# Layer 2 attention: VectorE adds the probabilities of eight key chunks, TensorE sums the added tile once and the other five chunks as before

## The chip, the cores and the metric

The program runs on one core of a Trainium2 chip. TensorE multiplies matrices from SBUF into PSUM, VectorE, ScalarE and GpSimd work on tiles, SyncE starts DMAs. The time is the device time of one execution in microseconds; a run counts with its slowest core, which here is the only one.

## The reference, cut to what matters

Four layers of a gated cross-attention network, one after the other. The change lies in the attention of the third (layer 2): 8 batch elements, 16 heads of 64, 100 latents as queries, and as keys the 1444 context rows and the 100 latents.

```python
def _L2_xattn_ref(x, latents, mask, ...):          # x: context (8, 1444, 128)
    xn = layernorm(x); ln = layernorm(latents)
    q = ln @ Wq
    kv = concatenate([xn @ Wkv, ln @ Wkv])         # 1544 keys
    sim = rmsnorm(q) * rmsnorm(k)                  # (b, 16, 100, 1544)
    attn = softmax(where(mask, sim, -max), axis=-1)
    out = attn @ v
    return out @ Wout + bout
```

The softmax needs, for each head and query, the sum of the exponentials over all 1544 keys.

## The kernel before, in words

The keys of a batch element `b` are cut into 13 chunks `c`: eleven of 121 rows (`CK`), one of 113 and the 100 latents. Keys lie on partitions; a row of the tile of scores `S_all[:, c, :]` holds 16 heads by 100 queries, 1600 float32. `S_all` is the front of the tile that the profile calls `arena`. Each batch element goes through two passes.

First pass, 13 chunks: TensorE projects the keys (`late,xkT`) and takes the scores (`qeff,xkT`); ScalarE squares the projections and scales scores; VectorE sums squares (L2336), scales a share of the scores (L2476) and keeps the running maximum over chunks in the tile `M` (L2489, L2491), 121 partitions by 1600.

Then `M` is turned, reduced to one shift for each head and query, and spread to all partitions as `mB`. From there on `M` is free until the first pass of the next batch element.

Second pass, again 13 chunks, a chain over three engines:

- VectorE subtracts `mB` from a whole chunk (L2525; chunk 0 in two halves, L2521) and counts `a2_scores_shifted` up.
- ScalarE takes the exponential in place (L1624; chunk 0 L1617) and counts `a2_probs_ready` up.
- TensorE waits for that count and runs two things on the chunk: four matmuls of 400 columns that weigh the context rows with the probabilities, and sixteen matmuls of 100 columns with a block of `ones` as weights, one for each head, which add the column sums of the chunk into a PSUM region beside it. In the rows these are `arena,ctxk`, `arena,ctxT` or `arena,early` (three tiles take turns as the context of a batch element) and `arena,ones`. In the trace each float32 matmul is two records, so `x8` is four matmuls and `x32` is sixteen.

Between the chunks each engine has other work at fixed places. VectorE prepares the context of batch element `b + 2`: `centre` after chunk 2 (L2025 to L2027), `variance` after chunk 4 (L2032, which waits for ScalarE's squares), `scale` after chunk 6 (L2038). After chunk 6 it sums the squares of the next queries (L2336 from `xn`), after 7 it takes the output of the element before (L2400), and after 9 it normalises the next queries (L2350). GpSimd inverts norms (L1783), and then multiplies and adds the gain and bias on the context of `b + 2` (L1768, L1770), 128 partitions by 1536. TensorE turns values after chunk 1, projects the output after 4, turns the next queries after 9 and carries them after 11 (`xnT,late`); that last step waits for a copy that ScalarE makes behind its last exponential. Batch elements 6 and 7 have no context to prepare.

When TensorE has ended chunk 12 it signals `a2_keys_used`. VectorE (L2551) and ScalarE (L1636) wait for it, copy the results out of PSUM, and the first pass of the next element goes on. The order on each engine is that of the program text; `link` makes VectorE wait for its own instruction to end.

Of the kernel before, what the change touches and what calls it, by code (L numbers as in the profile page):

```python
# [13 lines left out]
ALU = mybir.AluOpType  # L14
# [3 lines left out]
B, T, D = 8, 100, 128  # L18
H = 16
S2 = 1444  # L20
NCH = 12
CK = 121
# [13 lines left out]
GROUP = 4 * T  # L36
# [29 lines left out]
def flamingo(nc, A, out):  # L66
    ctx = ExitStack()
    with ctx:
# [5 lines left out]
        def sem(name):  # L74
            if name not in sems:
                sems[name] = ctx.enter_context(nc.semaphore(name))
            return sems[name]
# [16 lines left out]
        ones = sb("ones", [128, 128])  # L94
# [26 lines left out]
        M = sb("M", [128, 4 * GROUP])  # L121
        arena = sb("arena", [128, 13 * 1600])

        psum = ctx.enter_context(nc.psum_tensor("psum", [128, 8, BANK], F32))
# [98 lines left out]
        S_all, _ = carve(0, [128, 13, 4 * GROUP])  # L223
# [158 lines left out]
        ROOTS2 = ((0, B - 1), (B - 1, B), (0, 4), (4, B))  # L382
        TURNED_BY = ("dve",) * 5 + ("act", "dve", "act")
        SUMS = 1
        VALUES_TURNED, PROJECTED, QUERIES_TURNED, CARRIED = 1, 4, 9, 11
        VALUES_COPIED = 3
        TERNARY, SCALED = B - 2, 8
# [331 lines left out]
        def _(pe):  # L719
            def mm(o, l, r, start=True, stop=True, **k):  # L720
                return pe.matmul(o, l, r, start=start, stop=stop, skip_group_check=True, **k)  # L721
# [362 lines left out]
                filled(m)  # L1084


            g = LATE1
            turn_context(0, 0)
            pe.wait_ge(sem("late_by_dve"), STEP["late_normalised"])
# [15 lines left out]
            for k in range(3):  # L1105
                m = slot_gate(g, k, bank(6, D, BANK)[:, k * g.slots:(k + 1) * g.slots])
# [10 lines left out]
            for b in range(B):  # L1117
                for c in range(13):
                    if c < NCH:
                        norms(b, c + 1)  # L1120
                    if c == 0:
                        pe.wait_ge(ring.emptied["act"], ring.emptied_count("carried", b, 1))
                    for half in range(2):
                        s = fill("score", b, 2 * c + half)
                        if b > 0 and c == 0 and s == 2:
                            pe.wait_ge(sem("a2_contexts_copied_by_dve"), b)
                        for i in range(2):
                            j = 2 * half + i
                            m = mm(bank(2 * s + i, rows[c], GROUP), columns2(c), qeff[:, 4 * j:4 * j + 4, :])
                        filled(m)  # L1130
                    if c == SUMS and b > 0:
                        add_totals(b - 1)

                if b > 0:
                    project_values(b - 1)
                if b + 1 < B:
                    turn_context(b + 1, 0)
                for half in range(2):
                    pe.wait_ge(sem("a2_column_max"), 2 * b + half + 1)
                    s = fill("turn", b, half)  # L1140
                    for k in range(8):
                        h = 8 * half + k
                        m = pe.transpose(bank(2 * s + k // 4, T, BANK)[:, (k % 4) * CK:(k % 4 + 1) * CK],
                                         M[0:CK, h * T:(h + 1) * T], ident[0:CK, 0:CK])
                    filled(m)
                if b + 1 < B:
                    turn_context(b + 1, 1)
                pe.wait_ge(sem("a2_max_ready"), b + 1)
                s = fill("row", b, 0)
                filled(pe.transpose(bank(2 * s, 16, T), stat[0:T, 0, 0:16], ident[0:T, 0:T]))  # L1150
                if b + 1 < B:
                    project_queries(b + 1)
                for half in range(2):
                    pe.wait_ge(sem("a2_shift_ready"), 2 * b + half + 1)
                    s = fill("shift", b, half)
                    for i in range(2):
                        j = 2 * half + i
                        m = mm(bank(2 * s + i, 128, GROUP), ones[0:16, :], M[0:16, j * GROUP:(j + 1) * GROUP])
                    filled(m)
                if b + 1 < B:  # L1160
                    norms(b + 1, 0)

                for c in range(13):
                    r = rows[c]
                    if c == 0:

                        pe.wait_ge(ring.emptied["act"], ring.emptied_count("shift", b, 1))
                    else:
                        pe.wait_ge(sem("a2_probs_ready"), b * 14 + c + 2)
                    for j in range(4):  # L1170
                        if c == 0 and j % 2 == 0:
                            pe.wait_ge(sem("a2_probs_ready"), b * 14 + j // 2 + 1)
                        if c == 0 and j == 2 and b > 0:
                            pe.wait_ge(sem("a2_values_divided"), b)
                        m = mm(bank(4 + j, D, GROUP), chunk(b, c), S_all[0:r, c, j * GROUP:(j + 1) * GROUP],
                               start=c == 0, stop=c == 12)

                    for h in range(H):
                        at = 32 * (h % 4)
                        m = mm(psum[at:at + 32, 4 + h // 4, GROUP:GROUP + T], ones[0:r, 0:32],  # L1180
                               S_all[0:r, c, h * T:(h + 1) * T], start=False, stop=c == 12)
                    if c == 12:
                        m.then_inc(sem("a2_keys_used"), 1)
                    if c == VALUES_TURNED and b > 0:
                        turn_values(b - 1)
                    if c == PROJECTED and b > 0:
                        project_output(b - 1)
                    if c == SCALED and b == TERNARY:
                        pe.wait_ge(sem("stages_by_dve"), STEP["ternary_sums"])
                        s = fill("ternary", b, 0)  # L1190
                        filled(mm(bank(2 * s, 128, 2), ones[:, :], small[:, 16:18]))
                    if c == QUERIES_TURNED and b + 1 < B:
                        turn_queries(b + 1)
                    if c == CARRIED and b + 1 < B:
                        carry_queries(b + 1)
# [23 lines left out]
            for f in range(4):  # L1219
                m = mm(bank(3, 1, D), W["f2lnb"][:, f:f + 1], W["f2proj"][:, f, :], start=f == 0, stop=f == 3)  # L1220
# [9 lines left out]
            for bb in range(B):  # L1230
# [3 lines left out]
                for f in range(4):  # L1234
                    m = pe.transpose(bank(bb % 2, 128, BANK)[:, f * T:(f + 1) * T],
                                     ternary_hidden(bb)[:, f * 128:(f + 1) * 128], ident[0:T, 0:T])
# [3 lines left out]
                for f in range(4):  # L1240
                    m = mm(o, big2[:, (bb % 2) * 400 + f * T:(bb % 2) * 400 + (f + 1) * T], scaled_proj[:, f, :],
                           start=False, stop=f == 3)
# [4 lines left out]
            for bb in range(B):  # L1247
                if bb == 4:
                    pe.wait_ge(sem("stages_by_act"), STEP["q3T_ready"])
                    for half in range(2):  # L1250
                        m = mm(bank(half, D, HALF), W["k3T"][:, :], q3T[:, half * HALF:(half + 1) * HALF])
# [591 lines left out]
        def _(dve):  # L1843
            own = [0]

            def link(i):

                own[0] += 1
                i.then_inc(sem("dve_step"), 1)
                dve.wait_ge(sem("dve_step"), own[0])  # L1850
# [546 lines left out]
            def take_output(b):  # L2397
# [2 lines left out]
                dve.tensor_copy(attended2[:, b * D:(b + 1) * D], bank(2 * ring.slot_of("out", b, 0), T, D)  # L2400
                                ).then_inc(ring.emptied["dve"], 1)

            def take_shares(b):
                dve.wait_ge(ring.full, ring.full_count("sum", b, 0))
                link(dve.reciprocal(shares2[:, :], bank(2 * ring.slot_of("sum", b, 0), T, H)))
                dve.sem_inc(ring.emptied["dve"], 1)
# [60 lines left out]
            for b in range(B):  # L2467
                for c in range(13):
                    r = rows[c]
# [53 lines left out]
                for c in range(1, 13):  # L2523
                    r = rows[c]
                    dve.tensor_tensor(S_all[0:r, c, :], S_all[0:r, c, :], mB[0:r, :], ALU.subtract  # L2525
                                      ).then_inc(sem("a2_scores_shifted"), 1)
                    if c == 1 and b + 1 < B:
                        sum_key_squares(b + 1, 0)
                    if c == 2 and b == TERNARY:
                        sum_ternary()  # L2530
                    if b + 2 < B:
                        if c == CENTRE:
                            centre(b + 2)
                        if c == VARIANCE:
                            variance(b + 2, scratch)
                        if c == SCALE + 1:
                            scale(b + 2)
                    if c == SQUARES_SUMMED and b + 1 < B:
                        sum_query_squares(b + 1)
                    if c == OUTPUT_TAKEN and b > 0:  # L2540
                        take_output(b - 1)
                    if c == NORMALISED and b + 1 < B:
                        normalise_queries(b + 1)
# [361 lines left out]
```

## Time and profile before

| | |
|---|---|
| time, median of 3 runs | 2359.66 us (2355.35 to 2360.19) |
| the profiled execution | 2358.81 us, span 2357.0 us, granted clock 0.925 |
| TensorE busy | 2107.4 us, 89% of the span |
| VectorE busy | 1542.8 us, 65% |
| ScalarE busy | 1202.7 us, 51% |
| GpSimd busy | 569.8 us, 24% |
| chain that ended last | PE 57%, DVE 27%, ACT 7%, issue 6% |

PE is TensorE's matmuls, PEld its weight loads, DVE VectorE, ACT ScalarE, POOL GpSimd. L721 is the helper that issues nearly all matmuls, so matmuls are told apart by tiles. A bracket such as [3.37 <-DVE arena L2525] is idle time of the engine just before the row and what ended it. The eight batch elements of layer 2 lie between 1047 and 2072 us; each but the first takes 127 to 130 us. Batch element 4 is the stretch from 1561 to 1689 us, element 0 ends at 1174.6, element 6 at 1944.3 and element 7 at 2072.1.

### The profile page before, as it was taken

To read this page: it belongs to the slowest core of one execution; us is meant where nothing else is said; L and a number is where in the kernel's file an instruction comes from. 1 tells how busy PE (TensorE), PEld (TensorE's weight loads), DVE (VectorE), ACT (ScalarE), POOL (GpSimd) and SP (SyncE) were. 2 spreads that over 40 slices of the span, in tenths; PEclk is the share of its full clock that TensorE was granted. 3 is DMA by queue.
4 is the path that set the end of the run, shared out by engine and by line. 5 is a ranking of instruction groups with operands and counts; after the bars stand their busy time and mean duration, and the time that the engine had idled before them with its cause. 6 is when DMAs were issued, how large, how long until landed. Compare 5 with 4: busy or idle time off the path is not lost.

```text
span 2357.0 us, 44414 instructions
## 1 busy us (share of the span) xinstructions
PE 2107.4 (89%) x18360; PEld 1330.4 (56%) x18360; DVE 1542.8 (65%) x2330; ACT 1202.7 (51%) x2328; POOL 569.8 (24%) x207
## 2 busy tenths in 40 slices
PE   3799989998889988769999999999999999977698
PEld 2466666665666665434555555555555555545576
DVE  6566666666667776647787786868686858625621
ACT  1255445454545554336584756666575748422233
POOL 2110011011111110324353543343443515000000
PEclk6799999999999997669999999999999999887799
DMA  5445443344334532000000000000000000015100
GB/s 92 63 70 87 56 55 53 52 62 57 51 55 67 88 45 82 15 0 1 9 6 1 13 1 14 1 14 1 14 1 14 1 1 14 1 42 167 40 1 8
DMA packets 100904, 83.23 MB, mean 35 GB/s; under 512 B 44253, under 2 KB 96350, under 8 KB 100318
## 3 DMA queue, kind: packets, MB, share of 16 engines
q1 hardware_dynamic: 99838, 80.25, 20.3%
q8 instruction: 144, 2.36, 0.5%
q10 hardware_dynamic: 864, 0.15, 0.1%
q14 instruction: 58, 0.48, 0.1%
HBM read 40.63 MB, written 0.41 MB: 17 GB/s over the span
## 4 chain that ended last, share of the span: by engine, by line
PE 57%; DVE 27%; ACT 7%; issue 6%; POOL 1%; DMA 1%; DVEq 0%; ACTq 0%; SPq 0%; POOLq 0%
PE psum L721 54%; DVE M L2491 6%; DVE n L2336 4%; DVE arena L2260 3%; ACT arena L1599 2%; DVE arena L2476 2%; POOL rk L1783 1%; ACT arena L1509 1%; ACT arena L1459 1%; DVE stat L2502 1%; DVE n L2337 1%; DVE arena L2255 1%; DVE M L2510 1%; PE psum L907 1%; ACT arena L1463 1%
## 5 line engine op out<-in xcount | busy, mean ns | idle before, releaser
L1509 ACT ACTIVATE arena<-psum 121x800 f32<-121x800 f32 (+2 forms) x400 | 334.7, 840 | 371.4 <-PE psum L721 369.5
L1783 POOL TENSOR_TENSOR rk<-n,exponents 121x16 f32<-121x16 f32 (+1 forms) x112 | 347.7, 3105 | 512.1 <-DVEq L2338 512.1
L1599 ACT ACTIVATE arena<-psum,rk 121x100 f32<-121x100 f32 (+2 forms) x1248 | 311.0, 363 | 64.3 <-POOL rk L1783 47.1
L2255 DVE CUSTOM_DVE_ANT_0 arena<-psum,arena 100x722 bf16<-100x722 f32 x256 | 225.2, 908 | 139.4 <-PE psum L721 133.3
L721 PE MATMUL psum<-qeff,xkT 128*121 128x400 f32 (+2 forms) x832 | 297.9, 501 | 1.2 <-DVEq L2481 0.5
L2260 DVE TENSOR_REDUCE arena<-psum 100x1 f32<-100x722 f32 x256 | 225.1, 906 | 110.1 <-PE psum L721 106.9
L721 PE MATMUL psum<-arena 121*9 121x100 f32 (+3 forms) x6916 | 287.1, 262 | 6.7 <-ACT arena L1721 4.8
L721 PEld LDWEIGHTS psum<-qeff,xkT 128*121 128x121 f32 (+2 forms) x832 | 149.6, 182 | 152.7 <-issue 116.1
L721 PE MATMUL psum<-late,xkT 128*121 128x512 f32 (+2 forms) x448 | 226.5, 630 | 6.6 <-DVEq L2481 2.7
L721 PEld LDWEIGHTS psum<-arena 121*9 121x9 f32 (+3 forms) x6916 | 182.8, 98 | 66.3 <-ACT arena L1721 9.3
L1624 ACT ACTIVATE arena<-arena,kbias 121x1600 f32<-121x1600 f32 (+1 forms) x88 | 142.8, 1627 | 131.7 <-DVE arena L2525 130.2
L1740 POOL TENSOR_TENSOR qeff<-Psum,arena 128x1444 f32<-128x1444 f32 x16 | 46.9, 2932 | 655.7 <-ACT arena L1459 655.7
L2525 DVE TENSOR_TENSOR arena<-arena,mB 121x1600 f32<-121x1600 f32 (+1 forms) x96 | 201.3, 2137 | 6.0 <-DVE xn L2350 1.7
L2491 DVE SCALAR_TENSOR_TENSOR M<-arena,kbias,M 121x800 f32<-121x800 f32 (+1 forms) x176 | 178.3, 1050 | 17.6 <-DVE arena L2476 16.2
L2336 DVE TENSOR_REDUCE n<-Psum 121x16 f32<-121x1024 f32 (+2 forms) x104 | 126.9, 1220 | 39.3 <-ACT Psum L1564 36.6
L721 PEld LDWEIGHTS psum<-late,xkT 128*121 128x121 f32 (+2 forms) x448 | 82.2, 189 | 100.2 <-issue 92.8
L1564 ACT ACTIVATE Psum<-psum 121x1024 f32<-121x1024 f32 (+2 forms) x104 | 111.4, 1071 | 24.1 <-PE psum L721 24.0
L721 PE MATMUL psum<-late,M 96*100 96x361 bf16 (+1 forms) x336 | 95.5, 390 | 31.1 <-issue 14.0
L721 PE MATMUL psum<-arena,ctxk 121*128 121x400 f32 (+2 forms) x336 | 117.4, 498 | 2.8 <-ACT arena L1617 1.9
L721 PE MATMUL psum<-arena,M 96*100 96x361 bf16 (+3 forms) x512 | 103.6, 316 | 13.5 <-DVE arena L2260 8.5
L721 PE MATMUL psum<-arena,identb 121*121 121x400 bf16 (+1 forms) x384 | 101.9, 347 | 10.3 <-DMA M<-arena 4.9
L721 PE MATMUL psum<-arena,ctxT 121*128 121x400 f32 (+1 forms) x288 | 107.1, 515 | 0.9 <-ACT arena L1624 0.9
(519 smaller groups left out, 3059.9 us busy)
## 6 DMA issues: line engine op xcount, KB each, us to landing
ctxT<-in_ctxT SPq DMA_DIRECT2D x17, 722.0 KB, 5.2
late<-arena SPq DMA_DIRECT2D x48, 181.5 KB, 6.0
arena<-arena SPq DMA_DIRECT2D x48, 181.5 KB, 6.5
late<-arena SPq DMA_DIRECT2D x48, 179.5 KB, 7.3
arena<-arena SPq DMA_DIRECT2D x48, 179.5 KB, 7.5
arena<-in_e_W SPq DMA_DIRECT2D x2, 2048.0 KB, 13.0
early<-in_ctxT SPq DMA_DIRECT2D x5, 722.0 KB, 6.0
ctxk<-in_ctx SPq DMA_DIRECT2D x5, 665.5 KB
```

Of the source, the lines that this page charges most:

```text
L721: return pe.matmul(o, l, r, start=start, stop=stop, skip_group_check=True, **k)
L1509: act.activation(P3[0:r, d % PROBS, :].rearrange("p (a k) -> p a k", a=2), slot(s, r, GROUP), ACT.Exp).then_inc(ring.emptied["act"], 1)
L1564: act.activation(sq[0:rows[c], :].rearrange(pair, a=2), slot(ring.slot_of("norm", b, c), rows[c], BANK), ACT.Square).then_inc(ring.emptied ...
L1599: i = act.activation(S_all[0:r, c, h * T:(h + 1) * T], bank(2 * s + k // 4, r, GROUP)[:, (k % 4) * T:(k % 4 + 1) * T], ACT.Copy, scale=rk[ ...
L1624: act.activation(S_all[0:rows[c], c, :], S_all[0:rows[c], c, :], ACT.Exp, bias=kbias[0:rows[c], b, c:c + 1] if c < NCH else no_bias[0:T, 0 ...
L1783: pool.tensor_tensor(rk[0:r, at, :], n2[0:r, at, :], exponents[0:r, 0, :], ALU.pow).then_inc(sem("a2_norms_inverted"), 1)
L2255: i = dve.tensor_tensor_reduce(masked[:, n % 2, :, :], slot(s, T, KQ), mask_rows[:, k0:k0 + 2 * KQ].rearrange("p (a k) -> p a k", a=2), 1. ...
L2260: i = dve.tensor_reduce(top, slot(s, T, KQ), AX.XY, ALU.max)
L2336: link(dve.tensor_reduce(n2[0:r, at, :], squares[0:r, :].rearrange("p (h d) -> p h d", h=H), AX.X, ALU.add))
L2476: link(dve.tensor_tensor(mine.rearrange("p (h q) -> p h q", q=T), bank(2 * ring.slot_of("score", b, 2 * c) + 1, r, GROUP) .rearrange("p (h ...
L2491: i = dve.scalar_tensor_tensor(out=M[0:r, cols], in0=S_all[0:r, c, cols], scalar=bias, in1=M[0:r, cols], op0=ALU.add, op1=ALU.max)
L2525: dve.tensor_tensor(S_all[0:r, c, :], S_all[0:r, c, :], mB[0:r, :], ALU.subtract).then_inc(sem("a2_scores_shifted"), 1)
```

## The change

A function adds chunks of probabilities into `M` on VectorE: chunk 0 plus chunk 1 first, then chunks 2 to 7, seven additions, placed one each behind the subtractions of chunks 4 to 10. TensorE leaves the sixteen column sums away for chunks 0 to 7, takes them of `M` once in chunk 11, behind a wait for the seventh addition, and of chunks 8 to 12 as before.

```diff
+        ADDED, ADDED_FROM, ADDED_USED = 8, 4, 11
@@ TensorE
+            def column_sums(probs, r, stop):
+                for h in range(H):
+                    at = 32 * (h % 4)
+                    m = mm(psum[at:at + 32, 4 + h // 4, GROUP:GROUP + T], ones[0:r, 0:32],
+                           probs[:, h * T:(h + 1) * T], start=False, stop=stop)
+                return m
@@ TensorE, second pass, after the four matmuls of chunk c
-                    for h in range(H):
-                        at = 32 * (h % 4)
-                        m = mm(psum[at:at + 32, 4 + h // 4, GROUP:GROUP + T], ones[0:r, 0:32],
-                               S_all[0:r, c, h * T:(h + 1) * T], start=False, stop=c == 12)
+                    if c == ADDED_USED:
+                        pe.wait_ge(sem("a2_probs_added"), b + 1)
+                        column_sums(M[0:CK, :], CK, False)
+                    if c >= ADDED:
+                        m = column_sums(S_all[0:r, c, :], r, c == 12)
@@ VectorE
+            def add_probs(b, c):
+                dve.wait_ge(sem("a2_probs_ready"), b * 14 + c + 2)
+                i = link(dve.tensor_tensor(M[0:CK, :], S_all[0:CK, 0, :] if c == 1 else M[0:CK, :],
+                                           S_all[0:CK, c, :], ALU.add))
+                if c == ADDED - 1:
+                    dve.sem_inc(sem("a2_probs_added"), 1)
@@ VectorE, second pass, behind the subtraction of chunk c
+                    if ADDED_FROM <= c < ADDED_FROM + ADDED - 1:
+                        add_probs(b, c - ADDED_FROM + 1)
```

On VectorE, in the second pass of batch element 1, from the subtraction of chunk 7 to that of chunk 12, before. `arena<-arena,mB` are the subtractions, `xn<-psum,rk` is the normalising of the queries, `wideB<-psum` takes the output.

```order
L2525 TENSOR_TENSOR arena<-arena,mB 121x1600
L2400 COPY wideB<-psum 100x128
L2525 TENSOR_TENSOR arena<-arena,mB 121x1600 x2
L2350 TENSOR_TENSOR xn<-psum,rk 100x1024
L2525 TENSOR_TENSOR arena<-arena,mB 121x1600
L2525 TENSOR_TENSOR arena<-arena,mB 113x1600
L2525 TENSOR_TENSOR arena<-arena,mB 100x1600
```

The same place now, where the lines have moved down (the subtraction is L2541) and L2414 is the addition into `M`.

```order
L2541 TENSOR_TENSOR arena<-arena,mB 121x1600
L2414 TENSOR_TENSOR M<-M,arena 121x1600
L2409 COPY wideB<-psum 100x128
L2541 TENSOR_TENSOR arena<-arena,mB 121x1600
L2414 TENSOR_TENSOR M<-M,arena 121x1600
L2541 TENSOR_TENSOR arena<-arena,mB 121x1600
L2414 TENSOR_TENSOR M<-M,arena 121x1600
L2359 TENSOR_TENSOR xn<-psum,rk 100x1024
L2541 TENSOR_TENSOR arena<-arena,mB 121x1600
L2414 TENSOR_TENSOR M<-M,arena 121x1600
L2541 TENSOR_TENSOR arena<-arena,mB 113x1600
L2541 TENSOR_TENSOR arena<-arena,mB 100x1600
```

An addition of the size of a subtraction now stands behind each of the subtractions of chunks 7 to 10; the three other additions stand in the same way behind chunks 4, 5 and 6.

On TensorE, second pass of batch element 1, chunks 9 to 12, before. `ones` rows are the column sums, `ident,xn` turns the next queries, `xnT,late` carries them.

```order
L721 MATMUL psum<-arena,ctxk 128x400 x4
L721 MATMUL psum<-arena,ones 32x100 x16
L1031 MATMUL psum<-ident,xn 128x100 x8
L721 MATMUL psum<-arena,ctxk 128x400 x4
L721 MATMUL psum<-arena,ones 32x100 x16
L721 MATMUL psum<-arena,ctxk 128x400 x4
L721 MATMUL psum<-arena,ones 32x100 x16
L721 MATMUL psum<-xnT,late 128x100 x16
L721 MATMUL psum<-arena,lat 128x400 x4
L721 MATMUL psum<-arena,ones 32x100 x16
```

The same four chunks now:

```order
L722 MATMUL psum<-arena,ctxk 128x400 x4
L722 MATMUL psum<-arena,ones 32x100 x16
L1032 MATMUL psum<-ident,xn 128x100 x8
L722 MATMUL psum<-arena,ctxk 128x400 x4
L722 MATMUL psum<-arena,ones 32x100 x16
L722 MATMUL psum<-arena,ctxk 128x400 x4
L722 MATMUL psum<-M,ones 32x100 x16
L722 MATMUL psum<-arena,ones 32x100 x16
L722 MATMUL psum<-xnT,late 128x100 x16
L722 MATMUL psum<-arena,lat 128x400 x4
L722 MATMUL psum<-arena,ones 32x100 x16
```

From chunk 9 on TensorE has sixteen matmuls more than before, those of `M`; the eight sets that are gone all stood in front of chunk 8.

## Rows read from the trace of the kernel before

**Rows 1.** Busy time by engine over batch element 4; columns PE, PEld, DVE, ACT, POOL, PEclk

```profile
1561.20:1689.10 127.90, 124.97 (x828) 70.02 (x824) 96.55 (x97) 82.02 (x196) 55.22 (x17) 0.99 0.03 7
```

**Rows 2.** Groups by form, 950 to 2200 us; busy, mean ns | idle before

```profile
L2525 DVE TENSOR_TENSOR arena<-arena,mB 121x1600 f32<-121x1600 f32 x80 | 154.0, 1957 | 6.0 <-DVE xn L2350 1.7 <-DVE stat L2033 0.5
L1624 ACT ACTIVATE arena<-arena,kbias 121x1600 f32<-121x1600 f32 x80 | 129.8, 1627 | 111.3 <-DVE arena L2525 110.0
L721 PE MATMUL psum<-arena,ctxk 121*128 121x400 f32 x264 | 100.3, 524 | 2.1 <-ACT arena L1617 1.9 <-ACT arena L1624 0.3
L721 PE MATMUL psum<-arena,ones 121*32 121x100 f32 x2816 | 78.8, 252 | 0.0
```

**Rows 3.** Timeline, VectorE, second pass of element 4; start, duration, [idle before]

```profile
1643.57 3.56 DVE L2525 TENSOR_TENSOR arena<-arena,mB 121x1600 f32<-121x1600 f32 x2
...
1648.46 1.75 DVE L2032 TENSOR_REDUCE stat<-qeff 128x12 f32<-128x1536 f32 x1 [1.34 <-ACT qeff L1376]
...
1650.93 3.56 DVE L2525 TENSOR_TENSOR arena<-arena,mB 121x1600 f32<-121x1600 f32 x2 [0.50 <-DVE stat L2033]
1654.40 1.75 DVE L2038 TENSOR_TENSOR ctxT<-ctxT,stat 128x1536 f32<-128x1536 f32 x1
...
1659.82 3.55 DVE L2525 TENSOR_TENSOR arena<-arena,mB 121x1600 f32<-121x1600 f32 x2
1663.29 1.22 DVE L2350 TENSOR_TENSOR xn<-psum,rk 100x1024 f32<-100x1024 f32 x1
1664.75 10.35 DVE L2525 TENSOR_TENSOR arena<-arena,mB 121x1600 f32<-121x1600 f32 x3 [0.24 <-DVE xn L2350]
...
1689.27 0.99 DVE L2551 COPY mB<-psum 128x800 f32<-128x800 f32 x1 [14.16 <-PE psum L721]
```

**Rows 4.** Timeline, GpSimd, same stretch

```profile
1657.93 4.53 POOL L1783 TENSOR_TENSOR rk<-n,exponents 100x16 f32<-100x16 f32 x1 [5.04 <-DVEq L2338]
...
1662.54 4.14 POOL L1768 TENSOR_TENSOR ctxT<-ctxT,w_lnxg 128x1536 f32<-128x1536 f32 x1
...
1666.77 4.92 POOL L1770 TENSOR_TENSOR ctxT<-ctxT,w_lnxb 128x1536 f32<-128x1536 f32 x1
```

**Rows 5.** Timeline, TensorE, same stretch: chunks 8 and 9, the carrying, chunk 12

```profile
1667.96 2.95 PE L721 MATMUL psum<-arena,ctxk 121*128 121x400 f32 x8
...
1670.84 0.89 PE L721 MATMUL psum<-arena,ones 121*32 121x100 f32 x32
1671.67 2.95 PE L721 MATMUL psum<-arena,ctxk 121*128 121x400 f32 x8
...
1683.46 2.03 PE L721 MATMUL psum<-xnT,late 64*128 64x100 f32 x32
...
1685.42 2.95 PE L721 MATMUL psum<-arena,lat 100*128 100x400 f32 x8
```

**Rows 6.** Timeline, ScalarE, same stretch: the exponential of chunk 10

```profile
1668.41 1.63 ACT L1624 ACTIVATE arena<-arena,kbias 121x1600 f32<-121x1600 f32 x1 [3.37 <-DVE arena L2525]
```

**Rows 7.** Timeline, VectorE, end of batch element 0

```profile
1174.57 0.99 DVE L2551 COPY mB<-psum 128x800 f32<-128x800 f32 x1 [3.93 <-PE psum L721]
```

**Rows 8.** Timeline, VectorE, second pass of batch element 6

```profile
1911.74 0.29 DVE L2400 COPY wideB<-psum 100x128 f32<-100x128 f32 x1 [4.37 <-PE psum L721]
...
1916.88 5.30 DVE L2525 TENSOR_TENSOR arena<-arena,mB 121x1600 f32<-121x1600 f32 x3 [0.25 <-DVE xn L2350]
...
1944.29 0.99 DVE L2551 COPY mB<-psum 128x800 f32<-128x800 f32 x1 [13.33 <-PE psum L721]
```

**Rows 9.** Timeline, VectorE, second pass of batch element 7

```profile
2042.43 0.29 DVE L2400 COPY wideB<-psum 100x128 f32<-100x128 f32 x1 [12.25 <-PE psum L721]
...
2072.12 0.99 DVE L2551 COPY mB<-psum 128x800 f32<-128x800 f32 x1 [11.96 <-PE psum L721]
```

**Rows 10.** Granted clock: busy by engine and PEclk at element 4's second pass

```profile
1632.00:1642.00 10.00, 10.00 (x72) 5.12 (x76) 8.42 (x9) 6.82 (x6) 4.01 (x1) 0.86 0.00 0
```

**Rows 11.** Timeline, TensorE, first chunk of element 7's second pass

```profile
2018.01 5.67 PE L721 MATMUL psum<-arena,ctxk 121*128 121x400 f32 x8 [1.87 <-ACT arena L1617]
```

## The prediction

> **What bounds the kernel now.** I read the page's busy shares first, then busy time by batch element, then the groups by form, then the timeline of one second pass engine by engine. TensorE works 124.97 of the 127.90 us of batch element 4 [rows 1], so the length of an element is TensorE's work. In the groups [rows 2] the context matmuls wait only 2.1 us in all for the exponentials, while ScalarE idles 110.0 us for VectorE's subtractions: ScalarE follows VectorE directly, and TensorE has a backlog. The timeline shows how large it is. VectorE ends its last subtraction of element 4 at 1675.1 (1664.75 + 10.35) and then idles 14.16 us until TensorE has ended chunk 12 at about 1689.2 [rows 3]. That is the reserve, and the change spends it: it takes work off TensorE and puts more on the engine that feeds it.
>
> **What TensorE loses.** A chunk's context matmuls take 2.88 us (1667.96 to 1670.84) and its column sums 0.83 (1670.84 to 1671.67) [rows 5], 3.71 together. Thirteen sets of sums become six (five chunks and `M`), so 7 x 0.83 = 5.8 us go for each batch element, 46.5 us over eight. This is the whole gain, if nothing else binds.
>
> **What VectorE gets.** Seven additions, each 121 by 1600 float32 with both inputs in SBUF, which is the form of the subtraction: two of these in a row take 3.56 us [rows 3], so the second starts 1.75 behind the first and lasts 1.82. The addition is linked, which costs a restart of about 0.2 (0.24 behind the normalised queries [rows 3]). I take 1.97 for each, 13.8 us for each element, 110 us of VectorE in all. By itself that is just below the 14.16 us of reserve. But the reserve stands behind chunk 12, and the additions stand in front of chunks 5 to 11, each of which TensorE must wait for. So the steps of element 4 have to be walked through.
>
> **Walk through element 4.** Until chunk 4's subtraction ends at 1647.1 nothing changes on VectorE.
> - The first addition falls mostly into the wait for ScalarE's squares (1.34) and the 0.50 idle behind them [rows 3]; the second does not. Chunk 6, ended at 1654.49, ends 2.2 later.
> - The third addition stands before the scaling: that starts at 1658.6 instead of 1654.40, and chunk 7 ends at 1663.9.
> - The fourth: chunk 8 ends at 1667.8. TensorE is out of backlog here: it needs only 2.88 a chunk and waits for each exponential, which comes 1.83 behind the subtraction (0.2 and 1.63 [rows 6]).
> - GpSimd's inversion follows the query squares and now ends at 1666.5 (4.53 long), so the two gain and bias instructions run from there for 4.14 and 4.92 us [rows 4]. Before, they met the query normalising, which ran in its usual 1.22, and the last three subtractions, which took 10.35 together [rows 3] where the same three take 5.30 in element 6, which has no such GpSimd work [rows 8]: 5.05 lost. The first of them alone took 3.45 (ScalarE began on it at 1668.41 [rows 6]): it stood until GpSimd's first instruction ended at 1666.7. Now the fifth addition stands until about 1670.8 (2.9 lost) and chunk 9 until about 1675.8 (3.0 lost), together 5.9.
> - With those, chunk 9 ends at 1677.4, the sixth addition at 1679.2, the queries at 1680.5, chunk 10 at 1682.6 (before: 1668.2), the seventh addition at 1684.4, chunk 12 at 1688.1, which is 13.0 later than before (13.8 - 1.7 idle + 0.9 more lost).
> - TensorE starts chunk 10 when its exponential is ready, at 1684.5, and from there it is TensorE that binds: 3.71 for chunk 10; 2.88 + 0.83 + 0.83 = 4.54 for chunk 11 with the sums of `M`; 1.96 for carrying the queries (1683.46 to 1685.42 [rows 5]); 3.71 for chunk 12. That is 13.92, end at 1698.4, against 1689.2: 9.2 us later.
> The wait for the seventh addition itself is free: it is met at 1684.4, TensorE asks for it at 1691. Behind `a2_keys_used` stand both PSUM copies and the next first pass, in which TensorE has no slack, so the 9.2 stay.
>
> The Trainium skill (SBUF — State Buffer, "Who interferes with whom") states that a VectorE instruction with two SBUF inputs and a GpSimd instruction that reads SBUF exclude each other, the later one standing for the other's whole duration. The trace agrees with the 3.45 us of chunk 10. The rule speaks against this change, whose seven additions are all of that kind.
>
> **The other elements.** Elements 1, 2, 3, 5 have the work of element 4: 5 x 9.2 = 46.0. Element 0 has neither values to turn nor an output to project, so TensorE's backlog was shorter by about 2 (VectorE idled only 3.93 there, late latents filling the rest [rows 7]): +11. Element 6 has no context to prepare and no loss to GpSimd, and an idle stretch of 4.37 us before the output is taken [rows 8] in which additions fit. Six additions (11.8) less that and about 1 us of idle earlier put the end of chunk 10 from 1918.7 to 1925.1; with 1.83 and 13.92 TensorE ends at 1940.9 instead of 1944.2: -3.3. Element 7 idles 12.25 and 11.96 us [rows 9], more than the additions need: -5.8, the full cut. Sum: 46.0 + 11 - 3.3 - 5.8 = +47.9.
>
> **TensorE's clock.** In the changed passes of elements 0 to 5 TensorE stands about 15 us of 63, the longest stretch (about 6 us) right before chunk 9. The trace shows that stops cost clock afterwards: behind the turn of the maxima the granted clock is 0.86 over 10 us [rows 10], full speed mixed with 1.2 GHz, and in element 7, after several stops, a chunk took 5.67 instead of 2.88 [rows 11]. The cost in each of six elements is therefore between 0 and 2.8. Most slow stretches would fall where TensorE waits anyway, and 0.8 of slack lies before chunk 10; I take 0.9, 5.4 in all, nearer to the lower end.
>
> **Sum.** 2358.8 (profiled execution) + 47.9 + 5.4 = 2412.1. The median of the runs lies 0.85 above the profiled one: 2413.
>
> **Unknowns from both sides.** An addition could cost 1.75 (no restart seen) or 2.2, moving chunk 10 by -1.3 or +1.4: -8 or +8 over six elements. The loss to GpSimd could stay at 5.05 or reach 9.1 (both instructions whole): -5 or +19. The clock: -5 or +11. Below nothing: if GpSimd's work moved into a stretch with only PSUM inputs the 5.9 would go, -35; no reason puts it there.
>
> **Rivals.**
> - *Hidden additions, faster.* 13.8 is less than 14.16, so one would say that VectorE's idle stretch takes them all and TensorE's cut is kept: 2359.7 - 46.5 = 2313. For it: the sizes, and elements 6 and 7, where it partly holds. Against it: the idle stretch lies behind the last chunk, and TensorE's backlog at chunk 10 is only about 5 us (its exponential is there at 1670.0 [rows 6], TensorE ends chunk 9 at 1671.67 + 3.71 = 1675.4 [rows 5]), before TensorE becomes quicker. It would hold if TensorE could still find a ready chunk in each step. Chance 0.04.
> - *Milder.* The additions pack more densely and GpSimd's blocking is paid at another place, so that chunk 10 comes 4 earlier in each of six elements: 2413 - 24 - 5 = 2384. For it: idle stretches of VectorE not counted. Against: in element 4 the walk found all of them. Chance 0.13.
> - *Worse.* The blocking reaches 9.1 us and the clock costs 2.8 in each of six elements: + 6 x (3.2 + 1.9) = +31, 2444. For it: now five or more instructions with two SBUF inputs stand in GpSimd's way instead of three. Against: GpSimd has only two instructions there. Chance 0.13.
> - *Forecast*, VectorE becomes the bound of six of eight second passes: 2395 to 2432, chance 0.70.
>
> **Numbers.** 2413; the range takes in most of both neighbours: 2392 to 2440. A measurement can tell 0.2% (4.7 us) from no change. Faster by more than that 0.04, within it 0.02 (between the first two rivals), slower 0.94.
>
> **What would show it.** Right: TensorE's column-sum group falls from 13 to 6 sets an element, about 46 us less busy, while its idle time for ScalarE's exponentials rises from 2 to about 90 us; VectorE's idle before its PSUM copy falls from 14.2 to about 10; the additions last 1.82, one in each of elements 0 to 5 about 4.7; an element takes 137 us instead of 128; elements 6 and 7 get shorter by 3 and 6. Wrong: TensorE's context matmuls of chunks 5 to 10 still start without a wait, or element 4 takes under 130 us. Then the backlog or the price of an addition was misread.

## The result and the profile after

The changed kernel takes 2421.24 us (median of 4 runs, 2417.76 to 2423.33); the kernel before took 2357.51 in the same comparison. The ratio is 1.0269, 95% interval 1.0248 to 1.0289. Its profiled execution took 2423.33 us, span 2420.2. The forecast was 2413 us, range 2392 to 2440.

Busy time and span, from the page of the changed kernel:

```profile
span 2420.2 us, 40921 instructions
## 1 busy us (share of the span) xinstructions
PE 2097.9 (87%) x16568; PEld 1317.5 (54%) x16568; DVE 1650.5 (68%) x2386; ACT 1202.5 (50%) x2328; POOL 580.6 (24%) x207
```

VectorE has 108 us more. TensorE has 1792 matmul records fewer but only 9.5 us less busy time. Groups by form, 950 to 2200 us, changed kernel:

```profile
L2541 DVE TENSOR_TENSOR arena<-arena,mB 121x1600 f32<-121x1600 f32 x80 | 163.7, 2056 | 6.8 <-DVE xn L2359 2.1
L1633 ACT ACTIVATE arena<-arena,kbias 121x1600 f32<-121x1600 f32 x80 | 130.2, 1628 | 200.9 <-DVE arena L2541 200.7
L2414 DVE TENSOR_TENSOR M<-M,arena 121x1600 f32<-121x1600 f32 x48 | 106.9, 2227 | 0.0
L722 PE MATMUL psum<-arena,ctxk 121*128 121x400 f32 x264 | 104.5, 551 | 24.1 <-ACT arena L1633 22.2 <-ACT arena L1626 1.9
L722 PE MATMUL psum<-arena,ones 121*32 121x100 f32 x768 | 21.5, 252 | 0.0
```

Set beside [rows 2]: the column sums of full chunks fell from 78.8 to 21.5 us busy (28.7 with the 7.2 of the new group `M,ones`), and the context matmuls, which stood 2.1 us for ScalarE in all, now stand 24.1 in this group alone. ScalarE's idle time for VectorE's subtractions rose from 110.0 to 200.7. Who waited for whom, 1046 to 2134 us (total, times, longest):

```profile
ACT arena L1633 <- DVE arena L2541: 217.3, 71, 8.3
DVE mB L2569 <- PE psum L722: 75.2, 8, 13.2
PE psum L722 <- ACT arena L1633: 67.1, 30, 5.4
```

TensorE stood 67 us for exponentials. The context matmuls themselves became slower: the three groups of full chunks (`ctxk`, `ctxT`, `early`) rose from 263.8 to 287.7 us busy, which is part of why so little of the cut shows in TensorE's busy time. VectorE's idle time before its PSUM copy, 14.16 us in element 4 before [rows 3], is now 10.19. The second pass of element 4 in the changed kernel, VectorE and GpSimd, from the fourth addition (timeline: start, duration, [idle before]):

```profile
1709.68 1.84 DVE L2414 TENSOR_TENSOR M<-M,arena 121x1600 f32<-121x1600 f32 x1
...
1712.60 6.01 POOL L1777 TENSOR_TENSOR ctxT<-ctxT,w_lnxg 128x1536 f32<-128x1536 f32 x1
1713.49 1.82 DVE L2414 TENSOR_TENSOR M<-M,arena 121x1600 f32<-121x1600 f32 x1
...
1715.34 4.95 DVE L2541 TENSOR_TENSOR arena<-arena,mB 121x1600 f32<-121x1600 f32 x1
1718.68 4.89 POOL L1779 TENSOR_TENSOR ctxT<-ctxT,w_lnxb 128x1536 f32<-128x1536 f32 x1
...
1720.21 5.05 DVE L2414 TENSOR_TENSOR M<-M,arena 121x1600 f32<-121x1600 f32 x1
...
1726.76 1.82 DVE L2541 TENSOR_TENSOR arena<-arena,mB 121x1600 f32<-121x1600 f32 x1 [0.24 <-DVE xn L2359]
1728.51 1.82 DVE L2414 TENSOR_TENSOR M<-M,arena 121x1600 f32<-121x1600 f32 x1
1730.47 3.56 DVE L2541 TENSOR_TENSOR arena<-arena,mB 113x1600 f32<-113x1600 f32 x2
...
1744.21 0.99 DVE L2569 COPY mB<-psum 128x800 f32<-128x800 f32 x1 [10.19 <-PE psum L722]
```

and TensorE in the same stretch, chunks 9 to 12:

```profile
1722.00 4.65 PE L722 MATMUL psum<-arena,ctxk 121*128 121x400 f32 x8 [2.37 <-ACT arena L1633]
...
1730.30 2.95 PE L722 MATMUL psum<-arena,ctxk 121*128 121x400 f32 x8 [1.99 <-ACT arena L1633]
...
1736.89 0.89 PE L722 MATMUL psum<-M,ones 121*32 121x100 f32 x32
1737.61 0.87 PE L722 MATMUL psum<-arena,ones 113*32 113x100 f32 x32
1738.41 2.03 PE L722 MATMUL psum<-xnT,late 64*128 64x100 f32 x32
...
1740.37 2.95 PE L722 MATMUL psum<-arena,lat 100*128 100x400 f32 x8
```

The walk of the prediction can be laid over it by adding 46.25 us (its second subtraction starts at 1684.18 instead of 1637.93). It put the start of chunk 10 on TensorE at 1684.5, that is 1730.75; the trace has 1730.30. It put the end at 1698.4, that is 1744.65; the copy that waits for it starts at 1744.21.

Length of each batch element, from one PSUM copy of VectorE to the next (element 0 from the first whole-chunk subtraction):

| us | 0 | 1 | 2 | 3 | 4 | 5 | 6 | 7 | sum |
|---|---|---|---|---|---|---|---|---|---|
| before | 53.6 | 127.6 | 129.7 | 129.5 | 128.0 | 127.1 | 127.9 | 127.8 | 951.1 |
| changed | 65.7 | 139.2 | 136.6 | 139.4 | 137.0 | 139.3 | 130.5 | 118.9 | 1006.7 |
| difference | +12.2 | +11.6 | +6.9 | +9.9 | +9.0 | +12.2 | +2.6 | -8.9 | +55.6 |

The spans differ by 63.2. The other 7.6 us lie outside: the first subtraction starts 5.3 us later, in code that the change does not touch, and 2.3 come behind the last one of the table. In the profiled executions of this study that start lies anywhere between 1119.8 and 1135.1 us. So the sum of the table is the better measure for a profile. Each kernel has one profile, so how much of the 7.6 us the other runs of the changed kernel had is not known.

The table shows two lengths of a changed element, about 139 us (1, 3, 5) and about 137 (2, 4). They differ mainly in chunk 10. In elements 1, 3 and 5 it ran slow behind the wait for its exponential: its context matmuls took 4.65 us instead of 2.95, and from there to the end of the element it took 15.61 us instead of 13.91. Element 1, chunk 10:

```profile
1315.63 4.65 PE L722 MATMUL psum<-arena,ctxk 121*128 121x400 f32 x8 [2.67 <-ACT arena L1633]
```

In element 4 it was chunk 9 that ran slow, in front of another wait. Stretches of its chunk 9 and chunk 10 (stretch and its length, busy PE, PEld, DVE, ACT and POOL, granted clock, DMA share, GB/s):

```profile
1722.00:1726.60 4.60, 4.60 (x11) 2.21 (x12) 4.48 (x2) 0.00 (x0) 1.57 (x1) 0.63 0.00 0
1730.30:1733.20 2.90, 2.90 (x11) 1.45 (x11) 2.75 (x3) 0.87 (x1) 0.00 (x0) 1.00 0.00 0
```

### The profile page after: what moved, and what is told of

Its sections match the earlier page's. It is cut to its first block, busy times and chain, and to the rows that moved or that the text cites. A ratio compares the mean times of both kernels' runs of the same rounds, so it can differ in the third digit from the quotient of the medians.

```text
span 2420.2 us, 40921 instructions
## 1 busy us (share of the span) xinstructions
PE 2097.9 (87%) x16568; PEld 1317.5 (54%) x16568; DVE 1650.5 (68%) x2386; ACT 1202.5 (50%) x2328; POOL 580.6 (24%) x207
## 4 chain that ended last, share of the span: by engine, by line
PE 46%; DVE 36%; issue 8%; ACT 7%; POOL 1%; DMA 1%; DVEq 1%; ACTq 0%; SPq 0%; POOLq 0%
PE psum L722 44%; DVE M L2507 6%; DVE n L2345 5%; DVE M L2414 4%; DVE arena L2541 4%; DVE arena L2269 3%; ACT arena L1608 2%; DVE arena L2492 2%; POOL rk L1792 1%; ACT arena L1518 1%; DVE n L2346 1%; DVE stat L2518 1%; ACT arena L1468 1%; DVE arena L2264 1%; DVE M L2526 1%
## 5 line engine op out<-in xcount | busy, mean ns | idle before, releaser
L2541 DVE TENSOR_TENSOR arena<-arena,mB 121x1600 f32<-121x1600 f32 (+1 forms) x96 | 192.1, 2017 | 7.9 <-DVE xn L2359 2.1
L722 PE MATMUL psum<-arena,ctxT 121*128 121x400 f32 (+1 forms) x288 | 116.8, 559 | 25.9 <-ACT arena L1633 25.9
```

## The experiments

Each ran against the kernel before on the same chip. "Sum" is the last column of the table above for its profiled execution.

**The additions alone.** TensorE takes all sums itself.

```diff
-                    if c == ADDED_USED:
-                        pe.wait_ge(sem("a2_probs_added"), b + 1)
-                        column_sums(M[0:CK, :], CK, False)
-                    if c >= ADDED:
-                        m = column_sums(S_all[0:r, c, :], r, c == 12)
+                    m = column_sums(S_all[0:r, c, :], r, c == 12)
```

> The changed kernel, but TensorE takes the column sums of all 13 chunks itself, as before the change; the seven additions on VectorE stay and nobody reads their result. Theory A (VectorE's additions set the end of six second passes): TensorE's extra sets fall into its waits, the set for M is gone from the tail of chunk 11 (6 x 0.83 = 5 us less), element 7 gives back its 5.8: about 2424, within 10 us of the changed kernel. Rival B (TensorE still bounds, the change costs through its clock or through code): eight more sets and one fewer cost 46 us, about 2467. Rival C (TensorE's stops lower its clock and that is the loss): a busier TensorE keeps its clock, 2400 or less.

2417.81 us, ratio 1.0243 (1.0217 to 1.0270), sum 1000.0. Putting back matmuls that the prediction priced at 46 us cost nothing: TensorE does them while it would stand. Element 7 gives the counterproof, at 127.1 instead of 118.9 us: there TensorE is the bound, and the sets cost their full price. Rival B is out, and so is C as the account of the loss. A part of C is true, though. The granted clock of elements 1 to 5 was 0.975 here against 0.93 to 0.95 in the changed kernel, chunk 10 ran slow in one of them instead of three, and the five are 10.5 us shorter together. Of that, 3.5 is the set of `M` that is gone from the tail (0.69 each) and 3.4 the two chunks; the rest was not taken apart.

**The cut alone.** No additions, no wait; the denominators leave chunks 0 to 7 out.

```diff
                     if c == ADDED_USED:
-                        pe.wait_ge(sem("a2_probs_added"), b + 1)
                         column_sums(M[0:CK, :], CK, False)
@@
-                    if ADDED_FROM <= c < ADDED_FROM + ADDED - 1:
-                        add_probs(b, c - ADDED_FROM + 1)
```

> The changed kernel without the seven additions and without the wait for them: TensorE's instructions are those of the changed kernel, M is summed as it stands (the denominators leave chunks 0 to 7 out, so this is only a time). Theory A: TensorE is quicker than VectorE and ScalarE in chunks 3 to 7, so of the 5.8 us cut about 2.8 are left in elements 1 to 5, the whole in element 7: about 27 us less than before, 2331. Rival B (TensorE bounds each chunk): the whole 46 us, 2311. Additions then cost 2421 - 2331 = 90 us.

2328.16 us, ratio 0.9876 (0.9854 to 0.9899), sum 920.4. Elements 1 to 5 fall by 3.4 us on average, not by 5.8: in chunks 0 to 7 TensorE soon has to wait for VectorE's next subtraction even without additions. Chunk 3 of element 4, where the kernel before stood 0.26 us:

```profile
1635.42 2.95 PE L722 MATMUL psum<-arena,ctxk 121*128 121x400 f32 x8 [2.68 <-ACT arena L1632]
```

Elements 6 and 7, with less or no such wait, fall by 6.6 and 7.7, more than 5.8. In all the cut gave 30.7 of the 46.5 us that the prediction entered as the whole gain. The additions then cost 1006.7 - 920.4 = 86.3 us in the profiles, or 2421 - 2328 = 93 by the medians.

**The additions two chunks later.**

```diff
-        ADDED, ADDED_FROM, ADDED_USED = 8, 4, 11
+        ADDED, ADDED_FROM, ADDED_USED = 8, 6, 12
```

> The changed kernel with the additions behind the subtractions of chunks 6 to 12 in place of 4 to 10, and the sums of M taken in chunk 12 in place of 11. The work is the same. Theory A (the place of an addition in front of a subtraction that TensorE waits for is what costs): two additions no longer stand in front of chunk 10, TensorE's tail starts 3.9 us earlier in six elements: 2421 - 23 = 2398. Rival (the amount of VectorE's work counts, or the wait for M): no change, 2421.

2407.28 us, ratio 1.0197 (1.0170 to 1.0225), sum 995.9. The direction is right, the size is about half: 14 us by the medians, 10.8 by the sums. Chunk 10 in element 4 starts 121.1 us after the element's first copy instead of 123.0, 1.9 earlier and not 3.9: the expectation forgot that the first addition behind chunk 4 was nearly free, since it filled the wait for the squares. And chunk 10 ran slow here, at 4.51 us where the changed kernel has 2.95:

```profile
1724.09 4.51 PE L722 MATMUL psum<-arena,ctxk 121*128 121x400 f32 x8 [2.04 <-ACT arena L1633]
```

That is the clock's price met on the path, 1.6 us. It was met in all of elements 1 to 5 here, and in the changed kernel only in 1, 3 and 5.

**Five late chunks in the idle stretch.** The version meant to win.

```diff
+        ADDED = range(6, 11)
@@ TensorE, behind the four matmuls of chunk c
+                    if b == 0 or c not in ADDED:
+                        m = column_sums(S_all[0:r, c, :], r, b == 0 and c == 12)
+                    if b > 0 and c == 12:
+                        pe.wait_ge(sem("a2_probs_added"), b)
+                        m = column_sums(M[0:CK, :], CK, True)
@@ VectorE, behind chunk 12, late_latents, set_ternary and normalise_rows
+                if b > 0:
+                    add_probs(b)
```

> A version meant to be quicker than both: VectorE adds the probabilities of chunks 6 to 10 (four additions) behind all its other work of the second pass, in its idle stretch of 14 us; TensorE leaves the sums of these five away and takes those of M last, in chunk 12; element 0 as before the change. Theory A: 4 x 0.83 = 3.3 us less in each of seven elements, since the chunks are those for which TensorE has a backlog: 2357 - 23 = 2334. Rival (any addition delays the end, since VectorE's copy and the next pass wait): 2357 or more.

2331.73 us, ratio 0.9890 (0.9869 to 0.9911), sum 921.3: faster than both kernels, and 1.1% faster than the kernel before. Its four sets less in each of seven elements gave 29.8 us, nearly as much as the 30.7 of seven sets less in each of eight in the cut alone, because here they come off chunks for which TensorE has a backlog. The end of element 4:

```profile
1659.84 1.63 ACT L1633 ACTIVATE arena<-arena,kbias 113x1600 f32<-113x1600 f32 x1 [3.37 <-DVE arena L2541]
1661.46 1.81 DVE L2415 TENSOR_TENSOR M<-arena 121x1600 f32<-121x1600 f32 x1
...
1663.31 5.54 DVE L2415 TENSOR_TENSOR M<-M,arena 121x1600 f32<-121x1600 f32 x3
...
1670.78 0.87 PE L722 MATMUL psum<-M,ones 121*32 121x100 f32 x32
...
1671.72 0.99 DVE L2569 COPY mB<-psum 128x800 f32<-128x800 f32 x1 [2.87 <-PE psum L722]
```

The four additions end at 1668.9, TensorE takes `M` at 1670.8 without a wait, and VectorE still idles 2.87 us.

**The same seven additions in the idle stretch.** The edit is the one above with `ADDED = range(0, 8)`.

> The same seven additions of the same chunks 0 to 7 as in the changed kernel, but behind all of VectorE's other work of the second pass, and the sums of M last in chunk 12; element 0 as before the change. It tells the amount of added work from its place. Theory A (the place is what costs): the additions fill the idle stretch up to 1675.1 + 13.8 = 1688.9 in the times of element 4, TensorE ends at 1689.8 instead of 1689.2; elements 6 and 7 end 4 and 3 us later; in all +10 on before, 2367. Rival (13.8 us more on VectorE in each element cost what they cost wherever they stand): 2410 or more.

2359.37 us, ratio 0.9999 (0.9978 to 1.0021), sum 947.0. With the same additions of the same chunks that make the changed kernel 2.7% slower, the kernel is as fast as before (element 0 is left out of it, which had 12.2 of the 55.6). At this place TensorE waits for them once in an element, here at the end of element 4:

```profile
1679.40 11.12 DVE L2415 TENSOR_TENSOR M<-M,arena 121x1600 f32<-121x1600 f32 x6
```

```profile
1690.63 1.56 PE L722 MATMUL psum<-M,ones 121*32 121x100 f32 x32 [2.53 <-DVEq L2417]
```

The additions are not free at this place, they only use up what the cut gives. In elements 1 to 7 the cut alone stands at -31.6 us against the kernel before, the additions in the idle stretch at -4.1, the changed kernel at +43.4. So the seven additions cost 27.4 us here and 75.0 among the chunks. Of the 27.4, 17.5 are the waits for `M`, 2.4 to 2.8 us in elements 1 to 5 and 4.4 in element 7. The place decides most of the cost; what the idle stretch does not hold still has to be paid.

**Six late chunks.** `ADDED = range(5, 11)`.

> The version with additions in the idle stretch, with six chunks (5 to 10, five additions) instead of five. Theory A: TensorE's cut grows by 0.83 us, but the additions now end about 1 us after TensorE asks for M, so an element ends as before: the same 2331 within 3 us. Rival (TensorE alone sets the end): 7 x 0.83 = 6 us less, 2326.

2337.07 us, ratio 0.9900 (0.9866 to 0.9934), sum 919.9. The same as five, as expected. The last addition ends at 1681.84 in element 4 and TensorE takes `M` at 1681.95; VectorE's idle time before the copy is down to 1.07 us, and there is no reserve for more. In element 7 TensorE already waits 3.75 us for `M`.

**The changed kernel with a twelfth of GpSimd's gain and bias.** The other eleven parts are left out.

```diff
+                if b >= 2:
+                    kk, ks = kk[:, 0:1, :], [128, 1, D]
                 pool.tensor_tensor(kk, kk, bc(W["lnxg"][:, :], ks, 1), ALU.mult).then_inc(sem("a2_gained"), 1)
```

> The changed kernel, but GpSimd's gain and bias on the contexts of elements 2 to 7 run on one chunk of twelve only (left out: the other eleven). Theory A with blocking as read from the trace: 3.1 and 3.2 us of standing go in the second passes of elements 0 to 5, chunk 10 and TensorE's tail come 6.3 earlier: 2421 - 38 = 2383, and the two instructions of 4.95 and 5.05 us on VectorE fall back to 1.82. Rival (no blocking, the long durations are a mark of the profiler or hidden): 2421.

2376.98 us, ratio 1.0072 (1.0042 to 1.0101), sum 968.9, which is 37.8 less than the changed kernel. VectorE in element 4, chunk 9 and the sixth addition:

```profile
1691.41 1.96 DVE L2543 TENSOR_TENSOR arena<-arena,mB 121x1600 f32<-121x1600 f32 x1
1693.29 2.07 DVE L2416 TENSOR_TENSOR M<-M,arena 121x1600 f32<-121x1600 f32 x1
```

The 4.95 and 5.05 of the changed kernel are gone, and elements 0 to 5 are 39.5 us shorter together, 6.6 each. The blocking is real, and in the changed kernel it lies on the path with its whole length. In the kernel before, VectorE lost 5.05 us to it in element 4 and still idled 14.16 us for TensorE afterwards [rows 3], so there it was covered.

**Half additions.** `M[0:CK, 0:800]` in place of the whole; half of the sum over chunks 0 to 7 is left out.

> The changed kernel with additions of 800 of the 1600 columns (left out: half of the sum over chunks 0 to 7). Theory A: an addition falls from 1.82 to 0.99 us, six of them stand in front of chunk 10: 5 us less in each of six elements, 2421 - 30 = 2391. Rival (the cost is the wait and restart of each addition, not its length): 2415 or more.

2382.83 us, ratio 1.0098 (1.0071 to 1.0125), sum 971.0, which is 35.7 less. The first additions took 983 ns, the other six of each element 1393 on average. Elements 0 to 5 became 28.6 us shorter, near the 30 expected, and element 6 8.8. Length counts, not the number of waits.

**The ternary thresholds of element 6 earlier.** In the changed kernel TensorE stood in element 6 where the prediction had no wait:

```profile
1997.15 1.56 PE L1032 MATMUL psum<-ident,xn 100*128 100x100 f32 x8 [4.94 <-DVEq L2385]
```

L2385 frees the PSUM slot of the ternary sums; VectorE comes to it only behind chunk 12, and the turn of the queries needs that slot. First try: `set_ternary()` behind chunk 10 instead of at the end.

> The changed kernel with VectorE's ternary thresholds of element 6 behind chunk 10 instead of behind chunk 12. Theory: in element 6 TensorE stood 4.94 us before it turned the next queries, because the PSUM slot was still held by the ternary sums, which VectorE takes only behind its last subtraction; this wait goes and element 6 gets 4 us shorter, 126.5 instead of 130.5 us; the whole 2417. Rival (the wait is followed at once by another): no change in the length of element 6.

2415.71 us, ratio 1.0255 (1.0215 to 1.0295); element 6 took 129.6 us, 0.9 less. The rival came close: the whole threshold work of 3.5 us now stood in front of chunk 11, and TensorE waited there:

```profile
1989.30 0.88 PE L1032 MATMUL psum<-ident,xn 100*128 100x100 f32 x8 [1.48 <-DVEq L2385]
...
1996.70 4.65 PE L722 MATMUL psum<-arena,ctxT 113*128 113x400 f32 x8 [2.98 <-ACT arena L1633]
```

Second try: only the instruction that empties the slot goes behind chunk 10.

```diff
+                    if c == 10 and b == TERNARY:
+                        take_ternary()
```

> The changed kernel with only the first instruction of the ternary thresholds, the one that takes the PSUM slot's content and frees it, behind chunk 10; the 3.5 us of threshold work stay behind chunk 12. Theory: the slot is the only thing TensorE waited for (4.94 us), and nothing is put in front of chunks 11 and 12 but 0.3 us, so element 6 falls from 130.5 to about 125 us; its turn of the queries follows chunk 9 within 2 us. Rival (element 6 was long for another reason): 129 us or more.

2413.70 us, ratio 1.0212 (1.0172 to 1.0251). Element 6 took 125.0 us, 5.5 less than in the changed kernel and 2.9 less than before the change. Chunk 10 starts 3.8 us earlier, and it took 2.88 us instead of the 4.60 that it had behind the long wait. By itself the time does not tell it from the changed kernel, as the intervals overlap; the length of element 6 does.

## Why the prediction was right, and where a step missed

- *The reserve and the walk through element 4.* Right. Chunk 10 and the end lie within 0.5 us of the forecast. Elements 1 to 5 came out at +49.7 in sum; forecast 46.0 and 4.5 for the clock.
- *Price of an addition.* 1.82 us as long as GpSimd did not block it; one in each of elements 0 to 5 took 5.05 (mean 2.23 over 48). As forecast, though it met another one: the walk had the fifth addition and chunk 9 blocked, the trace has chunk 9 and the sixth addition. The loss was 6.4 us (4.95 + 5.05 less twice 1.82) against 5.9. GpSimd's first instruction started at 1712.60, yet VectorE's next addition still ran in 1.82 and GpSimd's took 6.01 instead of 4.14: this time GpSimd stood, by 1.87 us. So it was in elements 1 to 5; in element 0 GpSimd's ran in 4.07 and the order was that of the walk. With the rule that the prediction cited from the Trainium skill (SBUF — State Buffer, "Who interferes with whom"), that the two kinds of instruction exclude each other, this trace agrees in that either side is seen to stand. Who goes first was not what the walk assumed.
- *Element 0.* Forecast +11 and 0.9, measured +12.2.
- *Element 6.* Missed: forecast -3.3, measured +2.6. The failed step is "put the end of chunk 10 from 1918.7 to 1925.1; with 1.83 and 13.92 TensorE ends at 1940.9": it followed only the chunks and left out the PSUM slot that the turn of the queries needs. Its holder sits behind VectorE's last chunk, and VectorE had become late. TensorE stood 4.94 us for it, and chunk 10 behind that wait ran slow, at 4.60 us. With the slot freed earlier the element came to 125.0, 2.9 less than before, close to the forecast.
- *Element 7.* Forecast -5.8, measured -8.9. That TensorE sets the end here is right, the price of a set is not. The prediction took 0.83 us for each, the time from the first of the column sums to the next chunk. Without sums between them, chunks follow each other in 2.75 us, not in 2.88. Four of them in element 7:

```profile
2105.53 11.01 PE L722 MATMUL psum<-arena,ctxk 121*128 121x400 f32 x32
```

In element 7 the eight sets gave 8.1 us, about 1.0 each, and the set of `M` took 0.7 back. The first chunk took 4.54 us instead of 5.67 [rows 11], which gave another 1.1, and the first pass and the turn of `M` 0.3.

- *The clock.* Forecast 5.4 us. The trace shows slow chunks (4.65 in place of 2.95 for chunk 9 of element 4) mostly in front of a wait, as said, and the granted clock of element 4 fell from 0.99 to 0.95. TensorE's standing time is 67 us instead of the forecast 90, and the context matmuls of full chunks became longer by about 24 us. Where it stood differs too: the walk had about 6 us right before chunk 9 as the longest stretch, while in element 4 TensorE stood 2.7 before chunk 3, 3.1 before chunk 7, 2.4 before 9 and 2.0 before 10. On the path the clock shows in chunk 10: 1.7 us in each of elements 1, 3 and 5, 5.1 together, nothing in 0, 2 and 4, and 1.7 in element 6. So the size came out near the forecast, but that it lies before or behind the last wait by turns was not foreseen, and the 0.9 was a judgement. What the clock cost ahead of chunk 10 was not separated.
- *TensorE's cut, "the whole gain, if nothing else binds".* The term is mis-sized both ways: a set was worth about 1.0 us and not 0.83, and without additions only 3.4 us of the 5.8 were left in elements 1 to 5, on average. In elements 1 to 5 this did no harm to the forecast, as the walk already counted waits instead of the cut; in element 7 it is part of the miss. For the rival of hidden additions it would have: even with no additions at all the kernel took 2328, not 2313.
- *The total.* 2413 forecast, 2421 measured. The stretch with the change explains 55.6 us against 53.3 forecast; in the profile the rest lies in code outside it, whose length varies from run to run. That the two sums lie so close is partly luck: element 6 came 5.9 us worse than forecast, element 7 3.1 better.

## What to carry to other kernels

An idle stretch of an engine covers added work only if the work is put into that stretch, and only as much as fits: in elements 1 to 7 the same seven additions cost 75.0 us in front of the steps that feed TensorE and 27.4 behind the last of them. A good part of the difference is GpSimd: the run with a twelfth of its gain and bias was 30.7 us shorter than the changed kernel in the same elements. Before work is taken off the bound engine, look for which steps it has a backlog; only there does it get quicker. Walk the step order to the end of the shared buffers too: an engine that becomes late also frees its PSUM slots late.

## What the runs showed of the hardware

A 121x1600 float32 VectorE instruction with two SBUF inputs took 1.82 us alone and 4.95 to 5.05 when GpSimd worked on a 128x1536 tile at the same time; with GpSimd's instructions cut to a twelfth it took 1.96 to 2.07. The reverse also happened: a GpSimd instruction of 4.14 us that started while one such VectorE instruction was under way took 6.01, and the VectorE instruction that followed at once ran in its usual 1.82. The walk had not expected GpSimd to lose.

Context matmuls of one chunk took 2.95 us at a granted clock of 1.00 and 4.65 where it was 0.63, after TensorE had stood 2.37 us. A slow chunk 10 made the way from its start to the end of the element 1.7 us longer; behind a slow chunk 9, in element 4, chunk 10 started no later than elsewhere.
